# A two-layer network on one core: delta rule's blocks in two transfers each way, stacks loaded during the substitution, result stored from the residual's buffer

## What was changed

The buffers in DRAM for the blocks get another layout, (half, block column, row, 16). With it the diagonal blocks travel in two transfers with runs of 1 KB, instead of eight with runs of 64 bytes; the whole-array transfers to `low_d` and from `inv_d` become two each, with runs of 64 bytes. The loads of the next batch's stacks and input are issued after the blocks' load, behind a wait for `ema`; buffers in `work_a` are placed anew, so that what the loads overwrite is no longer needed then. The result is added into `x1` and stored from there. In the head some waits move by a slice. The weaving order is given per engine as cumulative counts (the five lists are equal), with other counts.

```diff
-        low_d = nc.dram_tensor("low_d", (P, T), F32, kind="Internal").ap()
-        inv_d = nc.dram_tensor("inv_d", (P, T), F32, kind="Internal").ap()
+        low_d = nc.dram_tensor("low_d", (2, P // 8, P, P // 8), F32, kind="Internal").ap()
+        inv_d = nc.dram_tensor("inv_d", (2, P // 8, P, P // 8), F32, kind="Internal").ap()
...
-        def diagonal(dram, c, r):
-            return dram.rearrange("(c r i) (x q j) -> c r q x i j", c=4, r=2, q=2, j=SUB)[c, r, r]
+        def diagonal(dram, r):
+            return dram[r].rearrange("x (c r i) j -> r (x c) (i j)", c=4, r=2)[r]
...
+            if b >= 2:
+                dve.wait_ge(sb_["stored"], 16 * (b - 1))
             nc.vector.tensor_tensor(x1[:, :], bank(0), moe[:, :], ALU.mult).then_inc(sa["gated"], 1)
...
-        def attention_sp(sp, b):
-            ofa, ofd = counted(A_COUNTS, b), counted(D_COUNTS, b)
-            if b:
-                sp.wait_ge(sd["mixed"], ofd("mixed"))
...
+        def loads_of(sp, b):
             sp.wait_ge(stack_written[b % RING], 16 * 12 * (b // RING + 1))
             sp.dma_start(xnT_b[:, :], xnT_d[b * P:(b + 1) * P, :]).then_inc(sa["xT"], 16)
             for e in range(2):
                 for n, to in enumerate((qS, kS)):
                     sp.dma_start(to[half_rows(e), :], stack_d[b, n, e].rearrange("s (d g) t -> (s d) (g t)", g=G0)
                                  ).then_inc(sa["stacked"], 16)
+
+        def attention_sp(sp, b):
...
             sp.wait_ge(sd["low"], ofd("low", 4))
-            sp.dma_start(low_d, low[:, 0:T]).then_inc(sd["low_out"], 16)
-            yield
-            sp.wait_ge(sd["low_out"], ofd("low_out", 16))
+            for q in range(2):
+                sp.dma_start(low_d[q].rearrange("x p j -> p x j"),
+                             low[:, 0:T].rearrange("p (x q j) -> p x q j", q=2, j=SUB)[:, :, q, :]).then_inc(sd["low_out"], 16)
+            yield
+            sp.wait_ge(sd["low_out"], ofd("low_out", 32))
             for r in range(2):
-                for c in range(4):
-                    a = (4 * r + c) * SUB
-                    sp.dma_start(tri[a:a + SUB, :].rearrange("p (i j) -> p i j", j=SUB), diagonal(low_d, c, r)
-                                 ).then_inc(sd["tri_in"], 16)
-            for n in range(SUB_SLICES):
+                sp.dma_start(tri[64 * r:64 * r + 64, :], diagonal(low_d, r)
+                             ).then_inc(sd["tri_in"], 16)
+            yield
+
+            if b + 1 < B:
+                sp.wait_ge(sd["ema"], ofd("ema", 1))
+                if b == 0:
+                    sp.wait_ge(sh["xnT_stored"], 16)
+                loads_of(sp, b + 1)
+            for n in range(SUB_SLICES - 1):
                 yield
             sp.wait_ge(sd["sub_added"], ofd("sub_added", SUB - 1))
             for r in range(2):
-                for c in range(4):
-                    a = (4 * r + c) * SUB
-                    sp.dma_start(diagonal(inv_d, c, r), tri_inv[a:a + SUB, :].rearrange("p (i j) -> p i j", j=SUB)
-                                 ).then_inc(sd["tri_out"], 16)
-            sp.wait_ge(sd["tri_out"], ofd("tri_out", 8 * 16))
-            sp.dma_start(inv_t[:, 0:T], inv_d).then_inc(sd["inv_in"], 16)
+                sp.dma_start(diagonal(inv_d, r), tri_inv[64 * r:64 * r + 64, :]
+                             ).then_inc(sd["tri_out"], 16)
+            sp.wait_ge(sd["tri_out"], ofd("tri_out", 2 * 16))
+            for q in range(2):
+                sp.dma_start(inv_t[:, 0:T].rearrange("p (x q j) -> p x q j", q=2, j=SUB)[:, :, q, :],
+                             inv_d[q].rearrange("x p j -> p x j")).then_inc(sd["inv_in"], 16)
...
                     if b and l == 0 and t == 0:
-                        act.wait_ge(s["stored"], 16 * b)
+                        act.wait_ge(s["final"], b)
                     nc.scalar.copy(v2[:, t * 512:(t + 1) * 512], bank(6)).then_inc(s["v_copied"], 1)
...
-                nc.vector.tensor_tensor(final, final, x1[:, :], ALU.add).then_inc(s["final"], 1)
+                nc.vector.tensor_tensor(x1[:, :], final, x1[:, :], ALU.add).then_inc(s["final"], 1)
...
-        A_LEAD = 76
-        A_AHEAD = (17, 0, 2, 1, 0, 0, 0, 0, 0, 4, 2, 0, 2, 0, 1, 0, 0, 0, 2, 2, 2, 1, 2, 1, 2, 1, 2, 2, 1, 6, 3, 0, 1, 1,
-                   1, 1, 2, 3, 1, 2, 1, 2, 1, 1, 1, 1, 0, 5, 1, 0, 1, 0, 1, 2, 0, 4, 0, 0, 0, 0, 0, 1, 1, 1, 0, 0, 1, 0)
-
-        HEAD_AHEAD = (0, 0, 0, 0, 0, 0, 0, 0, 0, 0, 0, 0, 1, 1, 1, 5, 3, 15, 4, 1, 10, 1, 0, 0, 0, 0, 0, 0, 0, 0, 0, 0, 0, 0,
-                      0, 0, 0, 0, 0, 0, 0, 0, 0, 1, 0)
...
+        A_AHEAD_OF_HEAD = {
+            "tensor": (0, 0, 0, 0, 0, 0, 0, 0, 0, 0, 0, 0, 30, 34, 35, 36, 37, 37, 38, 38, 42, 42,
...
+        A_AHEAD_OF_B = {
+            "tensor": (93, 93, 94, 94, 94, 94, 95, 96, 96, 100, 102, 102, 103, 103, 104, 104, 104, 105, 107, 109, 111, 112,
+                114, 116, 117, 118, 120, 122, 123, 126, 131, 131, 132, 133, 135, 135, 136, 138, 139, 141, 143, 144, 148, 149,
+                150, 151, 156, 156, 157, 157, 158, 158, 159, 162, 163, 163, 164, 164, 164, 164, 165, 166, 167, 168, 168, 169,
+                169, 169),
```

More of the change, by code:

```diff
@@ L348, in network @@
         take = taker(work_a, 17920)
+        mix = take(T)
+        level = take(T)
+        product = take(T)
+        qk_n = take(2 * T)
+        scaled = take(2 * T)
+        ema = take(T)
+        rows3 = take(3 * T)
+        low = take(3 * T)
+        inv_t = take(2 * T)
         conv = take(3 * T)
@@ L352, in network @@
         keep_in = take(T)
[L353 to L357, removed]
-        ema_in = take(T)
[L359 to L364, removed]
+        ema_in = take(T)
+        norm = [take(T), product]
         uw = take(2 * T)
@@ L367, in network @@
         stepT = take(T)
+        squares = [take(T), level]
         state = take(T)
@@ L399, in network @@
                         silu=3, gates=3, sigmoid=4, squares=2, sumsq=2, root=2, inverse=2, qk_n=2, scaled=2, ema_in=1,
-                        ema=1, rowsT=3 * NT, rows_act=3, kk=2, low=8, flipped=3, low_out=16, tri_in=128, tri_zero=2,
-                        sub_term=SUB - 1, sub_added=SUB - 1, tri_out=128, inv_in=16, level=1, product=1,
+                        ema=1, rowsT=3 * NT, rows_act=3, kk=2, low=8, flipped=3, low_out=32, tri_in=32, tri_zero=2,
+                        sub_term=SUB - 1, sub_added=SUB - 1, tri_out=32, inv_in=32, level=1, product=1,
                         product_copied=1, updated=1, added=1, uw_mm=1, uw_act=1, uw_dve=1, mn_mm=2, step=4, n_kept=4,
@@ L618, in delta_pe @@
             pe.wait_ge(sd["squares"], ofd("squares", 1))
-            nc.tensor.matmul(bank(2), cst[:, C_BLK32:C_BLK32 + P], squares[:, T:2 * T], start=True, stop=True
+            nc.tensor.matmul(bank(2), cst[:, C_BLK32:C_BLK32 + P], squares[1], start=True, stop=True
                              ).then_inc(sd["sumsq"], 1)
@@ L623, in delta_pe @@
             pe.wait_ge(sd["squares"], ofd("squares", 2))
-            nc.tensor.matmul(bank(3), cst[:, C_BLK32:C_BLK32 + P], squares[:, 0:T], start=True, stop=True
+            nc.tensor.matmul(bank(3), cst[:, C_BLK32:C_BLK32 + P], squares[0], start=True, stop=True
                              ).then_inc(sd["sumsq"], 1)
@@ L660, in delta_pe @@
             pe.wait_ge(sd["level"], ofd("level", 1))
-            pe.wait_ge(sd["inv_in"], ofd("inv_in", 16))
+            pe.wait_ge(sd["inv_in"], ofd("inv_in", 32))
             pe.wait_ge(sd["low"], ofd("low", 8))
@@ L817, in delta_act @@
             act.wait_ge(sd["silu"], ofd("silu", 1))
-            nc.scalar.square(squares[:, T:2 * T], conv[:, T:2 * T]).then_inc(sd["squares"], 1)
+            nc.scalar.square(squares[1], conv[:, T:2 * T]).then_inc(sd["squares"], 1)
             yield
@@ L822, in delta_act @@
             act.wait_ge(sd["silu"], ofd("silu", 2))
-            nc.scalar.square(squares[:, 0:T], conv[:, 0:T]).then_inc(sd["squares"], 1)
+            nc.scalar.square(squares[0], conv[:, 0:T]).then_inc(sd["squares"], 1)
             yield
@@ L835, in delta_act @@
                 act.wait_ge(sd["sumsq"], ofd("sumsq", m + 1))
-                nc.scalar.activation(norm[:, n * T:(n + 1) * T], bank(2 + m), ACT.Ln, bias=eps[:, 1:2]
+                nc.scalar.activation(norm[n], bank(2 + m), ACT.Ln, bias=eps[:, 1:2]
                                      ).then_inc(sd["root"], 1)
                 act.wait_ge(sd["root"], ofd("root", m + 1))
-                nc.scalar.activation(norm[:, n * T:(n + 1) * T], norm[:, n * T:(n + 1) * T], ACT.Exp, scale=-0.5
+                nc.scalar.activation(norm[n], norm[n], ACT.Exp, scale=-0.5
                                      ).then_inc(sd["inverse"], 1)
@@ L916, in attention_dve @@
                     g = m // 3 - 1
-                    if g == 0 and b:
-                        dve.wait_ge(sa["moe"], ofa("moe", NT))
+                    if g == 0:
+                        if b:
+                            dve.wait_ge(sa["moe"], ofa("moe", NT))
```

(91 more changed lines are left out.)

## The computation

```python
xn = layernorm(x); s = attention0(xn); g = silu(moe0(xn)); x = x + s * g
xn = layernorm(x); s = delta1(xn);     g = silu(local1(xn)); x = x + s * g

# inside delta1, per chunk of 32 tokens and per head:
attn = where(strict_lower, -(k * beta) @ k.T, 0)
for i in range(1, 32):                       # triangular inverse by substitution
    attn[i, :i] += attn[i, :] @ attn[:, :i]
attn = attn + eye
u, w = attn @ v_beta, attn @ k_beta          # then a recurrence over the 16 chunks
```

## Baseline

| | |
|---|---|
| time, median of three runs | 2586.17 us (2582.49 to 2589.87) |
| the profiled execution | 2592.03 us, its span 2589.9 us |
| mean granted TensorE clock | 0.849 |
| TensorE busy | 2052.0 us (79%) |
| ScalarE busy | 1407.6 us (54%) |
| VectorE busy | 1345.3 us (52%) |
| GpSimd busy | 532.3 us (21%) |
| chain that ended last | PE 50%, ACT 17%, DVE 16%, issue 9%, POOL 5%, SP's queue 2%, DMA 1% |
| work_a<-stack_d | x32, 512 KB each, 10.0 us to landing |
| work_a<-low_d, inv_d<-work_a | x64 each, 16 KB each, 1.8 and 1.7 us to landing |
| low_d<-work_a, work_a<-inv_d | x8 each, 256 KB each, 2.0 and 2.6 us to landing |

### One profiled run, no edit

One profiled execution on the slowest core, in us unless ns is written; L12 is line 12 of the kernel. 1 busy time (PEld: TensorE's weight loads), 2 busy tenths in 40 slices (PEclk: granted clock), 3 DMA queues, 4 the chain that ended last, 5 costly groups with the idle time before them and its releaser, 6 DMA issues.

```text
span 2589.9 us, 51223 instructions
## 1 busy us (share of the span) xinstructions
PE 2052.0 (79%) x20756; PEld 1168.7 (45%) x20756; DVE 1345.3 (52%) x3137; ACT 1407.6 (54%) x3613; POOL 532.3 (21%) x597
## 2 busy tenths in 40 slices
PE   4588467978798977988798878987898878987777
PEld 3134334445344634445344634554444634454434
DVE  5543365463746465454736464555636465555342
ACT  1652148752776347753767357643767357653433
POOL 1722040211303040302202050303202050301130
PEclk6689579987898979988898889987798979988877
DMA  9542020002000020002000020003000020000000
GB/s 281 167 134 64 13 50 2 2 9 46 14 3 1 15 54 3 1 14 55 1 3 5 15 49 3 1 14 54 1 2 5 15 50 3 1 14 6 1 1 5
DMA packets 98249, 75.93 MB, mean 29 GB/s; under 512 B 44579, under 2 KB 87932, under 8 KB 95966
## 3 DMA queue, kind: packets, MB, share of 16 engines
q1 hardware_dynamic: 93918, 66.35, 10.1%
q0 software_dynamic: 4096, 6.32, 1.5%
HBM read 41.55 MB, written 33.16 MB: 29 GB/s over the span
## 4 chain that ended last, share of the span: by engine, by line
PE 50%; ACT 17%; DVE 16%; issue 9%; POOL 5%; SPq 2%; DMA 1%; POOLq 0%; DVEq 0%; ACTq 0%
PE PS L579 5%; PE PS L1245 4%; ACT work_a L780 4%; PE PS L1280 4%; ACT area_b L1476 4%; PE PS L1382 4%; POOL area_b L1685 3%; DVE work_a L904 3%; PE PS L1353 3%; PE PS L1395 2%; DVE work_a L950 2%; PE PS L555 2%; PE PS L1315 2%; PE PS L1344 2%; ACT work_a L797 2%
## 5 line engine op out<-in xcount | busy, mean ns | idle before, releaser
L1685 POOL TENSOR_TENSOR area_b<-area_b,tables 128x256 f32<-128x256 f32 x256 | 212.8, 851 | 452.6 <-DVE area_b L1572 452.6
L780 ACT ACTIVATE work_a<-PS,work_a 128x512 bf16<-128x512 f32 (+3 forms) x512 | 263.4, 530 | 74.8 <-DVE work_a L904 73.3
L1476 ACT ACTIVATE area_b<-PS,neg_max 128x192 f32<-128x192 f32 (+1 forms) x512 | 201.9, 417 | 121.5 <-DVE neg_max L1612 74.6
L904 DVE TENSOR_REDUCE work_a<-PS 128x2 f32<-128x1024 f32 (+3 forms) x256 | 200.8, 820 | 101.8 <-PE PS L531 97.9
L797 ACT ACTIVATE work_a<-PS 128x1024 f32<-128x1024 f32 (+1 forms) x192 | 169.6, 883 | 119.2 <-PE PS L561 117.1
L1280 PE MATMUL PS<-area_b 64*128 64x192 f32 (+1 forms) x1024 | 163.7, 458 | 57.7 <-ACT shiftT L1462 28.6
L1245 PE MATMUL PS<-wqkv,area_b 128*128 128x512 f32 x384 | 199.9, 652 | 7.7 <-DVE area_b L1572 6.4
L1699 POOL TENSOR_TENSOR rstd_b<-var_eps_b,minus_half 128x4 f32<-128x4 f32 x16 | 16.4, 1025 | 876.1 <-DVE var_eps_b L123 876.1
L579 PE MATMUL PS<-work_a 128*64 128x512 f32 (+3 forms) x1024 | 179.3, 453 | 0.0
L1280 PEld LDWEIGHTS PS<-area_b 64*128 64x128 f32 x1024 | 110.9, 269 | 110.7 <-issue 39.0
L1492 ACT ACTIVATE area_b<-PS 128x768 f32<-128x768 f32 (+1 forms) x128 | 97.2, 760 | 96.6 <-PE PS L1323 96.6
(11 more groups left out here) (319 smaller groups left out, 4213.8 us busy)
## 6 DMA issues: line engine op xcount, KB each, us to landing
work_a<-stack_d SPq DMA_DIRECT2D x32, 512.0 KB, 10.0
stack_d<-area_b SPq DMA_DIRECT2D x48, 192.0 KB
stack_d<-area_b SPq DMA_DIRECT2D x32, 128.0 KB
area_b<-in_L_attn_x_dram SPq DMA_DIRECT2D x4, 512.0 KB, 5.4
slots_in<-work_a SPq DMA_DIRECT2D x8, 256.0 KB, 4.3
stack_d<-work_a SPq DMA_DIRECT2D x4, 512.0 KB, 7.1
work_a<-xnT_d SPq DMA_DIRECT2D x8, 256.0 KB, 2.8
work_a<-in_L_attn_x_dram SPq DMA_DIRECT2D x8, 256.0 KB, 15.1
```

The lines of the kernel that those rows point to most:

```text
L780: nc.scalar.activation(dump0[:, n % 2 * T:n % 2 * T + (i + 1) * P], PS[:, a:a + (i + 1) * P], ACT.Exp, bias=neg_max0[:, k:k + 1], accum_ou ...
L904: nc.vector.reduce_max(neg_max0[:, 2 * g * NT + i:(2 * g + 2) * NT:NT], at[:, :, Q_AT[i]:Q_AT[i] + (i + 1) * P], AX_X, negate=True).then_i ...
L1476: nc.scalar.activation(dump2[:, n % 4 * 256:n % 4 * 256 + w], PS[:, a:a + w], ACT.Exp, bias=neg_max2[:, k:k + 1], accum_out=sums2[:, k:k + ...
L1685: nc.gpsimd.tensor_tensor(to[:, n, :, r, :], src[:, n, :, 1 - r, :], table(2 * n + 1, t)[:, 32 * r:32 * r + 32].unsqueeze(1).to_broadcast( ...
```

## On the chip

Change in run time: +1.0%.

The changed kernel takes 2614.21 us (median; 2603.4 to 2622.48) beside 2588.48 us of the kernel before in the same sessions: ratio 1.0104, interval 1.0085 to 1.0122. It is 1% slower.

What follows compares the result with a forecast made beforehand. The prediction took TensorE's in-order program, busy 240 of about 290 us per batch, to bound the steady part. It summed 2586 - 12 (steady order) + 2 (experts) = 2576 us, range 2540 to 2608.

Steps and rivals of the forecast that it cites:

- the experts might start later: In the head, batch 0's scores stand before the other batches' projections, delaying the experts, at 174.48 us before: 2 us charged.
- The steady order: At the hand-over, one value-projection slice fewer ahead of the local layer's normalisation: about 1.8 us per batch, seven times, 12 us gained.
- The blocks: Block transfers: two with 1 KB runs save some 3 us each way, 64-byte whole-array pieces give it back: zero, ±2 us per batch.
- the early loads: Loads of the next batch's stacks: they land long before the first score matmul, held by its program place; counted as nothing.
- the store: Storing the result from the residual frees a buffer that nothing on the chain waited for: zero.
- The strongest way to the other side: 64-byte pieces land 3 us later than counted; the inverse is just in time for its matmul, every batch pays: 2600 us.

## Review

### Why the prediction was wrong

**The main cause is the new order of the head.** The prediction saw that the experts might start later and charged 2 us for it, a guess, with the remark that no row priced it. That term is the step that failed: the direction was right, the size more than ten times too small. The head's counts put back alone, with all the rest of the change in place, bring the kernel from 2614.2 to 2592.6 us; put alone into the kernel before they make it 2614.8 us instead of 2587.0, ratio 1.0106 beside the whole change's 1.0104. The mechanism is in the trace: with batch 0's scores first, the 84 stores of the other batches' stacks no longer go out beside them but in one stretch of 56.5 us on SyncE's queue, and the experts' loads stand behind them in that queue, so the first expert's matmul moved from 174.5 to 195.2 us and the end of batch 0's delta rule by 24 us. Before, 48 of these stores were hidden behind the scores; that they took SyncE 35.6 us to issue could be read in the trace of the kernel before, and was the row that was missed. What fills the stretch is the issuing: no gap of 0.1 us lies between two of the 84, and ScalarE, which makes the stacks, was done with a copy 3.5 to 9.5 us before its store was issued, from the second of the seven batches on. Giving ScalarE half of the stores to issue brought the experts only 5.7 us forward and the kernel to 2607.2 us, because its copies and its own issues, 0.74 us each on average, then became the limit.

The Trainium skill's page "Perfetto Trace Analysis", in the section "What 'DMA-bound' means", counts an issuing engine's sequencer that is solid with transfer slices as a bound of its own, apart from the data's movement. The trace agrees: 84 issues fill the 56.5 us between 131 and 188 us. The Trainium skill's page "DMA: Bandwidth & Descriptors", section "Issuing engines are not separate DMA queues", says that issuing from several engines saves only the sequencer's time, which is usually small beside the transfer. One issue was small here too, some 0.6 us against 2.2 to 3.1 us for a store to land; what wasn't small is the sum of 84 in one queue.

**The steady order was counted as a gain of 12 us and is a loss.** The steady order is that of the batches behind the head. The prediction's reason was that one value-projection slice fewer stands ahead of the local layer's normalisation at the hand-over, where a batch's delta rule ends: 1.8 us off the chain in each of seven batches. With these slices moved alone the kernel before became 8.5 us slower (2595.9 us, ratio 1.0035). VectorE's normalisation did come 1.1 to 2.4 us earlier at the seven hand-overs. But the step on from it was missed: GpSimd's rotation, which bounds that stretch, also waits in its own program for eight gather instructions, which in the kernel before end 11.3 us after most hand-overs, and the rotation used to start only 0.0 to 1.2 us behind them. So it came just 0.2 to 0.9 us earlier. On top, TensorE was left busy 3.06 of 6 us with the slice gone from there, and its granted clock fell: it was 0.57 to 0.63 in the next stretch at five of the seven hand-overs, six projections took 5.13 us instead of 2.74, and the first score came 34.0 to 34.6 us after the hand-over instead of mostly 32.3 to 33.3. With half of the gather left out as well the kernel took 2584.9 us; the rotation then started at 9.3 to 10.2 us and waited for VectorE. That shows the gather as the second gate, but not the prediction's 12 us: beside the kernel before it is 2.5 us, not clear of noise, and with less work. All new steady counts together cost 13 us, by two runs that differ in them alone (2592.6 and 2579.5 us); which of the other counts cost the rest wasn't tried.

**The blocks, the early loads and the store were judged right together.** The prediction had the blocks even within 2 us per batch, and the early loads and the store worth nothing. With the counts of before put back for the head and the steady part, these and the moved waits are all that is left of the change, and the kernel took 2579.5 us, ratio 0.9977 (0.9955 to 0.9998): 7 us faster, about 1 us per batch. The strongest way to the other side that the prediction named, 64-byte pieces that land late in every batch, is refuted by this run. Its premise held: in the kernel before, TensorE's matmul that reads the inverse started 0.09 us after the inverse had landed, in all eight batches. But the inverse didn't come later. The pieces do land 2.0 us later into DRAM, and issuing two transfers instead of eight gives back 2.65 us; in this run the way in took 7.7 us in the median and the way out 6.8, where they took 9.0 and 7.7. That points to the blocks as the source of the 7 us, but which of the parts makes them wasn't tried.

Counted together: 13 us of steady counts minus 7 us of moved data leave 6 us, and the head adds 22, which makes 28. The measured difference is 26 us; the kernel before itself differs by 1.5 us between the sessions. The parts don't simply add: alone in the kernel before, the head's counts cost 28 us and not 22.

### What to carry to other kernels

Before reordering an in-order program, list what each queue issues in the stretch and what stands behind it: 84 short issues that were hidden beside other work become a wait of their own when that work is moved ahead of them, though every engine's work is the same. Before counting a shorter chain as a gain, read when each other input of the next instruction is ready, the engine's own earlier instructions among them; here a second gate 0.0 to 1.2 us behind the first took most of the gain. And work that is moved out of a gap may have kept TensorE's clock up.

### What the runs showed of the hardware

Stores of 128 KB in 64-byte pieces landed in 4.0 us, where one of 256 KB in 2 KB rows took 2.0; loads likewise in 3.5 us instead of 2.6. So the small pieces took about twice the time into DRAM and a third more out of it. Where ScalarE and SyncE issued stores of the stacks side by side, ScalarE needed 0.74 us for one on average and SyncE 0.60. A GpSimd gather instruction held that engine's program for 1.0 us, and another 0.3 us passed before the next one. TensorE's granted clock was 0.60, near the lower of its levels (1.2 and 2.4 GHz), in the 6 us behind a stretch in which it had been busy 3.06 of 6 us.
